# Mixture-of-experts tiles: rows loaded by a transposing DMA, wider gate matmuls, and every step of a group in its own turn of the loop

**Trace summary.** The page is one execution under the profiler, slowest core; times in us unless marked ns, Lnnn a source line. Parts: engine busy times, 40 slices in busy tenths (PEclk is TensorE's granted clock), DMA queues, the critical chain, the costliest instruction groups (busy, mean ns, idle before and its releaser), DMA issues.

```text
span 2689.5 us, 53333 instructions
## 1 busy us (share of the span) xinstructions
PE 1865.4 (69%) x18802; PEld 1238.5 (46%) x18802; DVE 1586.1 (59%) x4891; ACT 1324.1 (49%) x2217; POOL 1037.0 (39%) x1041
## 2 busy tenths in 40 slices
PE   1212208999458978787898259998238888888986
PEld 0101107777324544444444147776115555555554
DVE  5787745666335577668666736565344566564443
ACT  1211107888425544444554048887114565655553
POOL 4777770000366556766244620000673343330000
PEclk7555558999759988888998579999557888988898
DMA  9532216666311111111000146665110111010000
GB/s 376 201 130 106 86 48 176 187 187 187 108 42 46 41 38 43 50 45 43 17 30 32 44 129 186 187 188 168 46 49 25 30 33 33 26 27 6 6 6 9
DMA packets 271194, 229.75 MB, mean 85 GB/s; under 512 B 24416, under 2 KB 245728, under 8 KB 269280
## 3 DMA queue, kind: packets, MB, share of 16 engines
q1 hardware_dynamic: 238176, 159.18, 19.2%
q0 software_dynamic: 32768, 67.17, 8.4%
HBM read 108.82 MB, written 117.44 MB: 84 GB/s over the span
## 4 chain that ended last, share of the span: by engine, by line
PE 49%; DVE 20%; POOL 13%; issue 12%; ACT 5%; DMA 1%; DVEq 0%; SPq 0%; ACTq 0%; POOLq 0%
POOL xg L503 11%; PE bank L667 5%; PE bank L655 4%; PE two_k L639 4%; PE two_k L641 4%; PE two_q L627 4%; PE bank L695 3%; DVE nmax L1425 3%; PE two_k L785 3%; PE bank L824 3%; DVE rarea L1296 3%; PE two_q L753 3%; PE bank L902 2%; PE bank L914 2%; PE two_q L761 2%
## 5 line engine op out<-in xcount | busy, mean ns | idle before, releaser
L520 POOL DMA_INDIRECT yk<-yg,idx_all x512 | 491.9, 961 | 741.7 <-DMA yg<-arena 308.2
L503 POOL DMA_INDIRECT xg<-rarea,idx_all x512 | 528.8, 1033 | 326.7 <-DVE idx_all L1289 173.3
L1425 DVE TENSOR_REDUCE nmax<-two_q 128x4 f32<-128x1024 f32 (+1 forms) x256 | 261.8, 1023 | 262.1 <-PE two_q L761 259.9
L1100 ACT ACTIVATE arena<-two_k 128x1024 f32<-128x1024 f32 (+1 forms) x256 | 221.0, 863 | 254.6 <-PE two_k L803 251.2
L1013 ACT COPY arena<-two_q 128x1024 f16<-128x1024 f16 x208 | 210.3, 1012 | 134.5 <-PE two_q L627 122.0
L1342 DVE SCALAR_TENSOR_TENSOR arena<-arena,two_k 128x256 f32<-128x256 f32 x208 | 87.7, 422 | 287.8 <-ACT arena L1021 287.8
L544 PE MATMUL bank<-con,xn 128*128 128x128 f32 x128 | 28.8, 366 | 313.9 <-ACT xn L974 258.9
L974 ACT ACTIVATE xn<-xs_all,ln 128x128 f32<-128x128 f32 x128 | 52.6, 482 | 281.1 <-DVE ln L1207 281.1
L627 PE MATMUL two_q<-con,arena 128*128 128x128 f16 x1664 | 129.7, 222 | 69.5 <-DMA arena<-xg 69.5
L639 PE MATMUL two_k<-wg,arena 128*128 x832 | 166.7, 202 | 10.6 <-issue 4.0
L1296 DVE SCALAR_TENSOR_TENSOR rarea<-rarea,s 128x160 bf16<-128x160 f32 x512 | 166.7, 382 | 3.8
(11 more groups left out here) (172 smaller groups left out, 4267.9 us busy)
## 6 DMA issues: line engine op xcount, KB each, us to landing
arena<-xg SPq DMA_DIRECT2D x208, 256.0 KB, 2.9
yg<-arena SPq DMA_DIRECT2D x208, 256.0 KB, 2.2
xg<-yk SPq DMA_DIRECT2D x52, 512.0 KB, 12.0
arena<-wdown SPq DMA_DIRECT2D x8, 1280.0 KB, 6.1
xg<-rarea,idx_all POOLq DMA_INDIRECT x512
yk<-yg,idx_all POOLq DMA_INDIRECT x512
arena<-wgate SPq DMA_DIRECT2D x4, 1280.0 KB, 15.1
xs_all<-x SPq DMA_DIRECT2D x8, 256.0 KB, 8.7
```

What stands on the lines that cost most here:

```text
L503: nc.gpsimd.indirect_dma_start(xg, bass.IndirectOffsetOnAxis(idx_all[:, b, c:c + 1], 0), xrow[:, b % 2, t, :], None).then_inc(scattered[b ...
L520: nc.gpsimd.indirect_dma_start(yk[:, n % YBUF, k, :], None, yg, bass.IndirectOffsetOnAxis(idx_all[:, s, c:c + 1], 0)).then_inc(gathered[n ...
L1100: nc.scalar.activation(pbuf[:, i:i + 2, 0:COLS[a]], two_k[:, :, 0:COLS[a]], ACT.Exp).then_inc(exp_done, 1)
L1425: nc.vector.tensor_reduce(nmax[:, k % 2, c:c + 64].rearrange("p (j c) -> p j c", j=2)[:, :, 0:QT], two_q[:, :, :].rearrange("p j (t k) -> ...
```

**Timings so far.**

| | before |
|---|---|
| median of 3 runs | 2691.22 us (2689.36 to 2693.34) |
| the profiled execution | 2692.34 us, span 2689.5 us |
| TensorE matmul busy | 1865.4 us, 69% |
| VectorE busy | 1586.1 us, 59% |
| ScalarE busy | 1324.1 us, 49% |
| GpSimd busy | 1037.0 us, 39% |
| mean granted TensorE clock | 0.81 of full speed |
| loads of `xg` to SBUF | 208 of 256 KB, 2.9 us from issue to landing |
| stores to `yg` | 208 of 256 KB, 2.2 us from issue to landing |

**Reference program.**

```python
# x: [4096, 128] after layernorm
probs = sigmoid(x @ router_w.T + expert_bias)
top_w, top_idx = top_k(probs, 8)
top_w = 2.5 * top_w / (sum(top_w) + 1e-9)
h1 = silu(einsum('th,eih->eti', x, w_gate))        # e = 160 experts, i = 64
routed = einsum('eti,ehi->th', h1 * combine.T[:, :, None], w_down)
out = routed + silu(x @ w_gate_shared.T) @ w_down_shared.T
```

**Patch.** SyncE's load of a group becomes one transposing DMA that writes `xeT` (columns of rows in the partitions) directly, into 6 buffers where there were 4; TensorE's `rows` and ScalarE's `copy_rows` go. The three gate matmuls of a tile, 64 columns each, become one of 128 columns (high part by high and rest weights side by side) and one of 64; a new reduction on VectorE, `add_low_weights`, adds the two halves into `hs` in SBUF, which `tanh` and `gated` read in place of PSUM. `turn_h` writes the high and the low halves to two banks and reports each by itself; ScalarE copies one out (`copy_high`) and VectorE the other (`copy_low`), where VectorE copied both. The steps of a group are spread over seven turns of the loops where they were spread over five; TensorE's register loads of the expert numbers (`experts_of`) come a step earlier. `ye` has 5 buffers where it had 3, and SyncE issues a group's store 14 turns behind its load where it was 8.

```diff
-XLD, YST = 4, 3
-XAHEAD = XLD + 4
+XLD, YST = 6, 5
+XAHEAD = XLD + 8
...
-    xg_load = xg.rearrange("(g t p) d -> g p t d", p=P, t=XG)
+    xg_load = xg.rearrange("(g n) d -> g n d", n=XG * P)
...
-        xe = carve(arena, 0, XLD * XG * 2 * D, F16).rearrange("p (i t d) -> p i t d", i=XLD, t=XG)
-        xeT = carve(arena, 8192, 2 * 2 * XG * P, F16).rearrange("p (i h n) -> p i h n", i=2, h=2)
+        xeT = carve(arena, 0, XLD * 2 * XG * P, F16).rearrange("p (i h n) -> p i h n", i=XLD, h=2)
+        hs = carve(arena, 36864, 2 * XG * INTER).rearrange("p (i t n) -> p i t n", i=2, t=XG)
...
-        e_x, e_g, e_h, e_y = bank[0:2], bank[2:4], bank[4:6], bank[6:8]
+        e_hh, e_g, e_hl, e_y = bank[0:2], bank[2:4], bank[4:6], bank[6:8]
...
                         if g >= XLD:
-                            sp.wait_ge(xe_turned, g - XLD + 1)
-                        sp.dma_start(xe[:, i % XLD, :, :], xg_load[i]).then_inc(xe_in[i % XLD], 16)
+                            sp.wait_ge(hid_full, g - XLD + 1)
+                        sp.dma_start_transpose(xeT[:, g % XLD, :, :], xg_load[i]).then_inc(xe_in[g % XLD], 16)
...
-                def rows(i):
+                def gate(i, experts_in):
                     g = l * XGROUPS + i
-                    pe.wait_ge(xe_in[i % XLD], 16 * (g // XLD + 1))
+                    pe.wait_ge(xe_in[g % XLD], 16 * (g // XLD + 1))
                     if g >= 2:
-                        pe.wait_ge(xeT_ready, g - 1)
-                    dst = e_x[g % 2][:, :].bitcast(F16)
-                    for h in range(2):
-                        for t in range(XG):
-                            c = (h * XG + t) * P
-                            mm = nc.tensor.transpose(dst[:, c:c + P], xe[:, i % XLD, t, h * D:(h + 1) * D], c16("ident"))
-                    mm.then_inc(xe_turned, 1)
-
-                def gate(i):
-                    g = l * XGROUPS + i
-                    pe.wait_ge(xeT_ready, g + 1)
-                    if g >= 2:
-                        pe.wait_ge(hu_ready, g - 1)
+                        pe.wait_ge(hs_ready, g - 1)
                     w = wg[:, :, :, :].rearrange("p e h n -> p (e h n)")
-                    for t, e in enumerate(experts_of(i)):
-                        dst = e_g[g % 2][:, t * INTER:(t + 1) * INTER]
-                        xh, xl = [xeT[:, g % 2, h, t * P:(t + 1) * P] for h in range(2)]
-                        nc.tensor.matmul(dst, xh, w[:, bass.ds(e, INTER)], start=(t == 0), stop=False, skip_group_check=True)
-                        nc.tensor.matmul(dst, xl, w[:, bass.ds(e, INTER)], start=False, stop=False, skip_group_check=True)
-                        mm = nc.tensor.matmul(dst, xh, w[:, bass.ds(e + INTER, INTER)], start=False, stop=True,
-                                              skip_group_check=True)
+                    for t, e in enumerate(experts_in):
+                        xh, xl = [xeT[:, g % XLD, h, t * P:(t + 1) * P] for h in range(2)]
+                        nc.tensor.matmul(e_g[g % 2][:, t * P:(t + 1) * P], xh, w[:, bass.ds(e, P)], start=(t == 0), stop=False,
+                                         skip_group_check=True)
+                        mm = nc.tensor.matmul(e_g[g % 2][:, t * P:t * P + INTER], xl, w[:, bass.ds(e, INTER)], start=False,
+                                              stop=True, skip_group_check=True)
                     mm.then_inc(hid_full, 1)
 
                 def turn_h(i):
                     g = l * XGROUPS + i
-                    pe.wait_ge(hh_ready, g + 1)
-                    pe.wait_ge(hl_ready, g + 1)
-                    if g >= 2:
-                        pe.wait_ge(hT_ready, g - 1)
-                    dst = e_h[g % 2][:, :].bitcast(F16)
-                    for h, src in enumerate((hh, hl)):
+                    for dst, src, made, copied, done in ((e_hh, hh, hh_ready, hTh_ready, hh_turned),
+                                                         (e_hl, hl, hl_ready, hTl_ready, hl_turned)):
+                        pe.wait_ge(made, g + 1)
+                        if g >= 2:
+                            pe.wait_ge(copied, g - 1)
                         for t in range(XG):
-                            c = (h * XG + t) * P
-                            mm = nc.tensor.transpose(dst[:, c:c + P], src[:, g % 2, t, :, :].rearrange("p c n -> p (c n)"),
-                                                     c16("ident"))
-                    mm.then_inc(h_turned, 1)
-
-                def down(i):
+                            mm = nc.tensor.transpose(dst[g % 2][:, :].bitcast(F16)[:, t * P:(t + 1) * P],
+                                                     src[:, g % 2, t, :, :].rearrange("p c n -> p (c n)"), c16("ident"))
+                        mm.then_inc(done, 1)
+
+                def down(i, experts_in):
                     g = l * XGROUPS + i
-                    pe.wait_ge(hT_ready, g + 1)
+                    pe.wait_ge(hTh_ready, g + 1)
+                    pe.wait_ge(hTl_ready, g + 1)
                     if g >= 2:
                         pe.wait_ge(ye_ready, g - 1)
                     w = wd[:, :, :].rearrange("p e n -> p (e n)")
-                    for t, e in enumerate(experts_of(i)):
+                    for t, e in enumerate(experts_in):
                         for h in range(2):
                             mm = nc.tensor.matmul(e_y[g % 2][:, t * D:(t + 1) * D], hT[:, g % 2, h, t * P:(t + 1) * P],
                                                   w[:, bass.ds(e, P)], start=(t == 0 and h == 0), stop=(h == 1),
                                                   skip_group_check=True)
                     mm.then_inc(y_full, 1)
 
-                for i in range(XGROUPS + 3):
+                to_gate = experts_of(0)
+                for i in range(XGROUPS + 5):
                     if i < XGROUPS:
-                        rows(i)
-                    if 0 <= i - 1 < XGROUPS:
-                        gate(i - 1)
-                    if 0 <= i - 2 < XGROUPS:
-                        turn_h(i - 2)
+                        gate(i, to_gate)
+                    if i >= 5:
+                        to_down = experts_of(i - 5)
                     if 0 <= i - 3 < XGROUPS:
-                        down(i - 3)
+                        turn_h(i - 3)
+                    if i + 1 < XGROUPS:
+                        to_gate = experts_of(i + 1)
+                    if i >= 5:
+                        down(i - 5, to_down)
...
-                def copy_rows(i):
-                    g = l * XGROUPS + i
-                    act.wait_ge(xe_turned, g + 1)
-                    if g >= 2:
-                        act.wait_ge(hid_full, g - 1)
-                    nc.scalar.copy(xeT[:, g % 2, :, :].rearrange("p h n -> p (h n)"),
-                                   e_x[g % 2][:, :].bitcast(F16)).then_inc(xeT_ready, 1)
-
                 def tanh(i):
                     g = l * XGROUPS + i
-                    act.wait_ge(hid_full, g + 1)
+                    act.wait_ge(hs_ready, g + 1)
                     if g >= 2:
                         act.wait_ge(hu_ready, g - 1)
-                    nc.scalar.activation(th[:, g % 2, :, :].rearrange("p t n -> p (t n)"), e_g[g % 2][:, 0:XG * INTER],
-                                         ACT.Tanh, scale=0.5).then_inc(th_ready, 1)
+                    nc.scalar.activation(th[:, g % 2, :, :], hs[:, g % 2, :, :], ACT.Tanh, scale=0.5).then_inc(th_ready, 1)
 
...
+                def copy_high(i):
+                    g = l * XGROUPS + i
+                    act.wait_ge(hh_turned, g + 1)
+                    if g >= 2:
+                        act.wait_ge(y_full, g - 1)
+                    nc.scalar.copy(hT[:, g % 2, 0, :], e_hh[g % 2][:, :].bitcast(F16)[:, 0:XG * P]).then_inc(hTh_ready, 1)
 
...
-                for i in range(XGROUPS + 4):
+                for i in range(XGROUPS + 6):
+                    if 0 <= i - 2 < XGROUPS:
+                        high(i - 2)
+                    if 0 <= i - 4 < XGROUPS:
+                        copy_high(i - 4)
+                    if 0 <= i - 6 < XGROUPS:
+                        copy_y(i - 6)
                     if i < XGROUPS:
-                        copy_rows(i)
-                    if 0 <= i - 1 < XGROUPS:
-                        tanh(i - 1)
-                    if 0 <= i - 4 < XGROUPS:
-                        copy_y(i - 4)
-                    if 0 <= i - 1 < XGROUPS:
-                        high(i - 1)
+                        tanh(i)
...
+                def add_low_weights(i):
+                    g = l * XGROUPS + i
+                    dve.wait_ge(hid_full, g + 1)
+                    if g >= 2:
+                        dve.wait_ge(th_ready, g - 1)
+                        dve.wait_ge(hu_ready, g - 1)
+                    halves = e_g[g % 2][:, :].rearrange("p (t h n) -> p t h n", t=XG, h=2)
+                    nc.vector.tensor_reduce(hs[:, g % 2, :, :], halves.rearrange("p t h n -> p t n h"), AX.X, ALU.add
```

(42 more changed lines are left out.)

**Effect.** The kernel now needs 3.3% less time.

The kernel after takes 2603.05 us (median of 4 runs, 2599.35 to 2606.46) where the one before takes 2691.4: the ratio is 0.9673, with an interval of 0.9658 to 0.9687, so 88 us less. The profiled execution has a span of 2604.7 us. All of it lies in the two expert loops. From the first load of rows to GpSimd's first work behind the loop, the first took 404.5 to 711.3 us and takes 404.0 to 664.3 (46.5 us less), the second 1570.9 to 1877.5 and 1523.4 to 1789.3 (40.7 us less). Between the copies of two groups' results lie 2.43 us on average (groups 10 to 95 of the first loop) where it was 2.84.

The account below looks back on a forecast made before the run. The prediction took ScalarE, 2.13 us a group, to bound the expert loops at a 2.25 us period: 2,691 - 141 + 10 = 2,560 us, leaned up to 2,570 us, range 2,525 to 2,730.

Parts of the forecast that it names:

- TensorE at 1.84 us a group, by 24/36 of its busy time: Expert stages: removing 12 of a group's 36 matmuls, at an equal share each, cuts TensorE from 2.76 to 1.84 us.
- ScalarE the longest engine, 2.13 us, a period of 2.25: Expert loops: ScalarE, at 2.59 - 1.01 + 0.55 = 2.13 us a group, sets the period, plus a little: 2.25 us.
- 1.92 had been forecast: VectorE in the expert stages: 1.72 us a group, with a halved copy and an added reduction, becomes 1.92 us.
- not 0.55: VectorE's new reduction of 512 elements: about 0.55 us, estimated from 1.02 us for 1,024.
- 0.68 had been forecast: Expert loops: a group gets 0.68 us shorter, on 208 groups.
- the 2.93 us taken for a group before: First expert stage before the change: 305 us for 104 groups, taken as 2.93 us a group.
- That ScalarE and handoffs were near the limit before: First expert stage before: TensorE (2.76 us) and ScalarE (2.49) of 2.93 us a group near the limit, handoffs taking the rest.
- Two more turns give back 10 us, and a lean of 10 us up: Expert loops: two more turns to fill and drain cost some 10 us; then a slight lean up, 2,560 to 2,570 us.
- The forecast of 2,570 us: Whole kernel: 2,570 us, range 2,525 to 2,730; chances 0.68 faster, 0.05 the same, 0.27 slower.
- the 141 us of gain: Both expert stages: 0.68 us less on each of 208 groups, 141 us off the time.
- The transposing load, at twice its half, would need 2.8 us and eat nearly all the gain: DMA in the expert stages: if transposing doubles the load's half of 1.85 us a group, about 2.8 us, nearly no gain.
- The way to slower, 4 us a group through that load,: Expert stages: the transposing load makes a group last 4 us, time about 2,915 us; chance of slower overall 0.27.

**Why the prediction was right in its direction and missed the pace.**

The main cause of the 88 us is that TensorE's own instruction stream for a group of four tiles became shorter, 2.43 us for 2.84, and that stream, not any wait, sets the pace of the 208 groups: 208 x 0.40 = 83 us. It lost the turning of the rows (0.36 us between its first and last weight load) and 0.56 us of the gate step (0.94 to 0.38), and got back 0.49 us in the gaps between its steps. Register loads of the expert numbers stand in two of these gaps; that they took longer (0.42 us on average for 0.33) is about 0.17 us of it, and 0.13 us are in front of the gate, where no load stands. With the expert numbers loaded once for a stage (every group then uses the same four experts), and so without loads and address arithmetic in the loop, the kernel took 2543 us, 60 less than the 2603 of the kernel after. With the four numbers for the gate loaded two by two, one load more in each group, it took 2768 us, in part because the granted clock fell from 1.00 to 0.55.

- **TensorE at 1.84 us a group, by 24/36 of its busy time.** The busy time came out so, 188 us for 2,443 matmuls, some 102 groups of 24, 1.85 us. The step that failed is to take busy time for the length of the stream: that was 2.43 us. Two register loads of 0.42 us on average stand in it and count as idle.
- **ScalarE the longest engine, 2.13 us, a period of 2.25.** Its rows sum to 2.21 us and VectorE's to 2.20, where 1.92 had been forecast (the terms given for it add up to 1.94; the reduction took 0.69 us, not 0.55). Both wait for TensorE, at 2.43 us. So the gain per group was 0.40 us where 0.68 had been forecast; 0.09 of the difference is that the 2.93 us taken for a group before was the stage's length over 104, start and end included, while the loop's pace was 2.84.
- **That ScalarE and handoffs were near the limit before.** TensorE alone set the pace. With the expert numbers loaded once, the kernel before took 2598 us, as fast as the kernel after; only then was ScalarE full (busy 147.5 of 150 us, 131.6 without that edit).
- **Two more turns give back 10 us, and a lean of 10 us up.** The turns did not: 87 us came off the two loops together, 4 us more than the groups' pace explains. The forecast of 2,570 us came within 33 us partly by luck: the 141 us of gain were 58 too many, and these 20 us, which no run bears out, took a third of that back.
- **The transposing load, at twice its half, would need 2.8 us and eat nearly all the gain.** Its packets and the store's cost 2.6 us a group (1.08 of 2.43), and TensorE did not wait for a load in the steady loop. It cost 25 us by another way: with a plain load of the same bytes the kernel took 2578 us, and the register loads were 0.366 us on average, not 0.419.
- **The way to slower, 4 us a group through that load,** did not come: a group took 2.43 us.

Which parts were needed: with the gate matmuls narrow again the kernel took 2706 us, no faster than the kernel before; with the steps of a group in near turns, and the stores issued 10 turns behind the loads and not 14, 2776 us. The transposing load was not undone by itself with the rows turned on TensorE as before, since all eight PSUM banks are in use; that was not tried. Nor were the added buffers or the turning into two banks undone by themselves. Not settled is why a third of the register loads take 0.4 us and more: with the plain load it is a sixth of them, so the transposing DMA has part in it, but with the gate's numbers loaded two by two, three quarters of the remaining loads of four did, at a lower DMA share (0.71 for 1.10).

**What to carry to other kernels.**

An engine that is 75% busy can be the one that sets the pace: where an engine loads registers and computes addresses, lay the starts of its steps side by side before and after, and count the gaps that the profile calls issue. Price a matmul whose address comes from a register by the spacing of its weight loads, not by its busy time: here joining two such matmuls into one wider one was worth 103 us, 0.44 of the 0.54 us a group in the gate step itself; with the narrow ones the granted clock was lower too, 0.84 for 1.00. And check a named wait against the end of what it names; a copy that ended 0.3 us earlier held nobody up.

**What the runs showed of the hardware.**

A register load of four numbers took 325 ns at least and 333 ns in the median, and up to 779 ns beside the transposing DMA (1,016 ns with the plain load in its place). The Trainium skill ("DMA: Bandwidth & Descriptors", section "Latency and other measured facts") gives such a load a floor of about 600 ns. The traces are well below it, and the measurement decides. A load of two numbers took longer than one of four: 530 ns at least and 535 ns in the median, in the one run that had such loads.

The transposing load moves 256-byte packets. The hardware queue's rows, before (450 to 700 us) and after (450 to 640 us):

```profile
q1 hardware_dynamic: 91560, 45.47, 63.1%
```

```profile
q1 hardware_dynamic: 124555, 41.29, 108.3%
```

By packets over share x 16 engines that is 27.6 ns a packet before and 26.4 ns after. In the kernel after, the load's 256-byte packets took 26.3 ns on average and the store's 512-byte packets 28.2 ns. The Trainium skill ("Advanced Engine Details and Errata", section "X-Bar Transpose (TRN2)") holds transposing DMAs as fast as regular ones. By the time of their packets this load cost nearly twice the plain one, twice the packets at 26.3 ns each; the measurement decides. But a share over 1 was no limit: the loop with the expert numbers loaded once moved 243 GB/s at a share of 1.18, where the kernel after moved 219 at 1.10 (450 to 600 us of both).

A pause of half a microsecond more in each group brought the granted clock of the stretch from 1.00 to 0.55, so mostly at the lower of its two levels, 1.2 GHz, and the three matmul steps stretched by 0.65 us, more than the 0.47 us of the pause itself; with 0.26 us less in the other gaps, a group went from 2.43 to 3.28 us.
